# Narrow attentions of a vision transformer: values laid out by DMA through DRAM, scores in two PSUM banks, another order of the chunk

**Profile.** The page is one execution under the profiler, slowest core; times in us unless marked ns, Lnnn a source line. Parts: engine busy times, 40 slices in busy tenths (PEclk is TensorE's granted clock), DMA queues, the critical chain, the costliest instruction groups (busy, mean ns, idle before and its releaser), DMA issues. The chain is left out here.

```text
span 932.1 us, 16890 instructions
## 1 busy us (share of the span) xinstructions
PE 854.9 (92%) x6194; PEld 608.5 (65%) x6195; DVE 447.4 (48%) x903; ACT 387.8 (42%) x857; POOL 186.7 (20%) x207
## 2 busy tenths in 40 slices
PE   6899888999998799999989789999999999999997
PEld 5556656677775467777668466765687566666776
DVE  5566676777744412222268666551104566633111
ACT  2366653453542022333243864554151455532332
POOL 0610003444500134445200012220000000002232
PEclk9999999999988899999999999999999999997999
DMA  8000000000004967112150019000000211102111
GB/s 294 1 2 1 1 2 0 1 2 1 1 2 102 256 182 198 46 51 46 39 164 3 0 45 258 6 2 28 1 1 1 56 50 50 52 19 97 43 51 34
DMA packets 30638, 51.07 MB, mean 55 GB/s; under 512 B 3750, under 2 KB 23752, under 8 KB 30572
## 3 DMA queue, kind: packets, MB, share of 16 engines
q1 hardware_dynamic: 22140, 36.09, 14.0%
q0 software_dynamic: 4416, 9.84, 3.8%
q10 hardware_dynamic: 4016, 4.23, 1.4%
HBM read 43.30 MB, written 6.83 MB: 54 GB/s over the span
## 5 line engine op out<-in xcount | busy, mean ns | idle before, releaser
L79 PE MATMUL banks<-con 128*128 128x512 f32 (+1 forms) x206 | 95.1, 572 | 3.0 <-DVEq L2136 1.4
L1846 PE MATMUL banks<-moe_wu,moe_xf 96*128 x256 | 92.1, 505 | 1.6 <-ACT moe_xf L1954 0.8
L634 PE MATMUL banks<-x,a_wqkv 96*96 96x272 f32 x288 | 74.6, 397 | 0.9 <-PEq L457 0.5
L1846 PEld LDWEIGHTS banks<-moe_wu,moe_xf 96*128 96x128 f32 x256 | 47.5, 195 | 31.4 <-issue 4.8
L944 ACT ACTIVATE a_vt<-banks 102x384 f32<-102x384 f32 x96 | 41.9, 488 | 50.4 <-PE banks L710 50.1
L154 ACT ACTIVATE ln_sq<-x 96x544 f32<-96x544 f32 x32 | 21.1, 658 | 93.2 <-DVE x L146 93.2
L634 PEld LDWEIGHTS banks<-x,a_wqkv 96*96 96x96 f32 x288 | 45.4, 164 | 18.2 <-issue 3.2
L79 PEld LDWEIGHTS banks<-con 128*128 128x128 f32 x206 | 38.4, 202 | 25.9 <-issue 22.4
L2151 DVE TENSOR_TENSOR moe_hid<-banks,moe_gs 128x384 f32<-128x384 f32 x32 | 17.9, 558 | 77.6 <-PE banks L1846 77.6
L710 PE MATMUL banks<-con,a_vx 96*102 96x96 f32 x384 | 42.7, 253 | 7.4 <-ACT a_vt L944 6.1
L2008 POOL DMA_INDIRECT moe_xs<-moe_x_rows,moe_taken x32 | 31.2, 974 | 76.1 <-PE banks L1830 54.2
(11 more groups left out here) (409 smaller groups left out, 1772.2 us busy)
## 6 DMA issues: line engine op xcount, KB each, us to landing
moe_wu<-in_moe_up SPq DMA_DIRECT2D x16, 576.0 KB, 8.9
f_w<-in_f_e SPq DMA_DIRECT2D x10, 576.0 KB, 14.6
moe_wd<-in_moe_down SPq DMA_DIRECT2D x16, 288.0 KB, 9.9
patch_px<-in_patches SPq DMA_DIRECT2D x4, 768.0 KB, 9.4
f_wu<-in_f_up SPq DMA_DIRECT2D x4, 582.0 KB
f_wd<-in_f_down SPq DMA_DIRECT2D x4, 576.0 KB
f_x_rows<-f_xtok ACTq DMA_DIRECT2D x4, 384.0 KB, 3.4
a_wqkv<-in_a_wqkv SPq DMA_DIRECT2D x3, 432.0 KB, 8.3
```

The source lines that it names most:

```text
L79: self.nc.tensor.matmul(self.ps[bank][:, 0:width], self.ident, self.con[:, 0:width], start=True, stop=True)
L634: last = nc.tensor.matmul(ps[2 + m][0:HD, 0:CW], wqkv[:, a, j * D + m * HD:j * D + (m + 1) * HD], chunk(x, c)[:, a], start=a == 0, stop=a ...
L1846: last = nc.tensor.matmul(ps[2 + 2 * p + u][:, 0:BW], xf[0:KU[a], p, a], wu[0:KU[a], bass.ds(e, 1), a, u * BW:(u + 1) * BW].rearrange("p e ...
```

**Starting point.**

- time, median of 3 runs: 940.45 us
- lowest, highest: 934.12, 948.63 us
- the profiled execution: time / span: 934.18 / 932.1 us
- TensorE (PE) busy: 854.9 us, 92%
- VectorE (DVE) busy: 447.4 us, 48%
- ScalarE (ACT) busy: 387.8 us, 42%
- GpSimd (POOL) busy: 186.7 us, 20%
- mean granted TensorE clock: 0.973

**Reference program.**

```python
h = concatenate([cls_tok, tokens(x)])               # 64 x 17 x 192
h = h + L0_attn(layernorm(h))                       # a0, narrow, rms norm on each head of q and k
h = h + L0_ffn(layernorm(h))                        # wide attention g0, then 16 routed experts
h = h + L1_attn(layernorm(h)); h = h + L1_ffn(layernorm(h))
h = h + L2_attn(layernorm(h))                       # a2, narrow
h = h + L2_ffn(layernorm(h))
h = h + L3_attn(layernorm(h))                       # a3, narrow and quantum
h = h + L3_ffn(layernorm(h))
# a narrow attention:
q, k, v = split(x @ qkv_w.T + qkv_b)                # 12 heads x 16
attn = softmax(einsum('bhid,bhjd->bhij', q, k) / 4)
out = einsum('bhij,bhjd->bihd', attn, v).reshape(B, S, 192) @ proj_w.T + proj_b
# a3 adds: fid = |<s_i|s_j>|^2 of normalised 8-dim complex states, softmax(fid) @ x, mixed by sigmoid(qw)
```

**Modification.** In the three narrow attentions values are no longer projected like keys, spread and transposed. `values(c)` projects them with the tokens as the stationary operand, so that they come out token by token; ScalarE copies them to `vtok`; the sync queue stores them to a DRAM tensor (four transfers a chunk) and reads them back (six transfers a chunk, one for each head of a half, in runs of 16 floats) into the spread layout, on a `vt` that is zeroed once. `spread_values`, `turn_values` and the eviction of `vt` are gone. In the spread layout the head now runs fastest (k, h) and not slowest (h, k). Scores use banks 4 and 5 in turn. Both halves of the keys are spread by VectorE in all three stages. The orders of all engines in a chunk are rearranged, and the loads ahead are split into four parts, each issued behind the next chunk's values. The load of 97-row expert weights is split into 96 rows and one.

```diff
@@ class ClassWeights, ExpertWeights @@
+    PARTS = ((0, 1), (2, 3), (4,), (5,))
...
+    def load_part(self, sp, part):
+        if part == 0:
+            sp.dma_start(self.gw[:], self.dram["gw"]).then_inc(self.gw_in, 16)
+        for i in self.PARTS[part]:
...
-            sp.dma_start(self.wu[:, e], self.dram["up"][e]).then_inc(self.w_in[e], 16)
+            sp.dma_start(self.wu[0:HD, e], self.dram["up"][e, 0:HD]).then_inc(self.w_in[e], 16)
+            if self.rows > HD:
+                sp.dma_start(self.wu[HD:, e], self.dram["up"][e, HD:]).then_inc(self.w_in[e], 16)
@@ stage_narrow_attention @@
+        kx = sb("kx", [HD, 2, 2, IC, N * HH])
+        vtok = sb("vtok", [128, 2, 2 * D + HD])
+        vt_rows = sb("vt", [(N + 1) * HH, 2, 2 * IC, HD])
+        vt = vt_rows[0:N * HH].rearrange("p c (a i) d -> p c a i d", a=2)
+        PC = 4 * HH * N
+        p = sb("p", [128, 2, 2 * HP * N])
+        pt = sb("pt", [N * HH, 2, 4, 128])
+        mx = sb("mx", [128, 2, 2 * HP])
+        sm = sb("sm", [128, 2, 2 * HP])
+        v_rows = nc.dram_tensor(name + "_v_rows", (NC, 2 * CW + 1, HD), F32).ap()
...
+            def write_values(c):
+                rows = v_rows[c, 0:2 * CW].rearrange("(a t) d -> t a d", a=2)
+                for u in range(2):
+                    sp.wait_ge(v_taken, 2 * c + 1)
+                    sp.dma_start(rows[128 * u:128 * (u + 1)], vtok[:, c % 2, u * D:(u + 1) * D].rearrange("p (a d) -> p a d", a=2)).then_inc(v_written, 16)
+                for a in range(2):
+                    sp.wait_ge(v_taken, 2 * c + 2)
+                    sp.dma_start(rows[256:CW, a], vtok[SLOT * (a + 1) - (CW - 256):SLOT * (a + 1), c % 2, 2 * D:2 * D + HD]).then_inc(v_written, 16)
+
+            def read_values(c):
+                sp.wait_ge(v_written, 64 * (c + 1))
+                if c < 2:
+                    sp.wait_ge(vt_zero, c + 1)
+                else:
+                    sp.wait_ge(ctx_ready, GPC * (c - 1))
+                for h in range(HH):
+                    sp.dma_start(vt_rows[h::HH, c % 2, :, h * HW:(h + 1) * HW],
+                                 bass.AP(v_rows.tensor, c * (2 * CW + 1) * HD + h * HW, [[HD, N + 1], [N * HD, 2 * IC], [1, HW]])).then_inc(v_in[c % 2], 16)
+
+            sp.wait_ge(vt_zero, 1)
+            sp.dma_start(v_rows[:, 2 * CW:2 * CW + 1].rearrange("c t d -> t c d"), vt_rows[0:1, 0, 0:NC]).then_inc(v_padded, 16)
+            write_values(0)
+            sp.wait_ge(v_padded, 16)
+            read_values(0)
+            for c in range(NC):
+                if c + 1 < NC:
+                    write_values(c + 1)
+                    read_values(c + 1)
+                for w in ahead:
+                    w.load_part(sp, c)
...
+            def values(c):
+                if c in carried:
+                    pe.wait_ge(before.ready, c + 1)
+                if c >= 1:
+                    pe.wait_ge(v_taken, 2 * c)
+                if c >= 2 and quantum:
+                    pe.wait_ge(xt_taken, 2 * (c - 2) + 1)
+                elif c >= 2 and rms:
+                    pe.wait_ge(head_log, NT * (c - 1) + 2)
+                for u in range(2):
+                    for a in range(2):
+                        tokens = chunk(x, c)[:, a, 128 * u:128 * (u + 1)]
+                        nc.tensor.matmul(v_bank[:, u * D:(u + 1) * D], tokens, wqkv[:, a, 2 * D:3 * D], start=a == 0, stop=a == 1)
+                for a in range(2):
+                    tokens = chunk(x, c)[:, a, CW - SLOT:CW]
+                    for m in range(2):
+                        last = nc.tensor.matmul(v_bank[SLOT * m:SLOT * (m + 1), 2 * D:2 * D + HD], tokens,
+                                                wqkv[:, a, 2 * D + m * HD:2 * D + (m + 1) * HD], start=a == 0, stop=a == 1)
+                last.then_inc(v_proj, 1)
...
             def scores(g):
                 c = g // GPC
                 pe.wait_ge(qk_ready, NT * c + NT)
-                pe.wait_ge(k_spread, 2 * c + 2)
-                if g >= 1:
-                    pe.wait_ge(shifted, g)
+                for a in range(2):
+                    pe.wait_ge(k_spread[a], c + 1)
+                if g >= 2:
+                    pe.wait_ge(shifted, g - 1)
+                elif quantum:
+                    pe.wait_ge(s_factor if g else s_taken, 1)
+                bank = ps[4 + g % 2]
                 for i in range(GI):
                     i16 = (g % GPC) * GI + i
                     for a in range(2):
                         o = (i // 4) * HN * N + a * HH * N
-                        last = nc.tensor.matmul(ps[4][SLOT * (i % 4):SLOT * (i % 4 + 1), o:o + HH * N],
+                        last = nc.tensor.matmul(bank[SLOT * (i % 4):SLOT * (i % 4 + 1), o:o + HH * N],
                                                 q[:, c % 2, a, i16 * N:i16 * N + SLOT], kx[:, c % 2, a, i16, :],
                                                 start=True, stop=True)
...
-            def turn_values(g):
-                c = g // GPC
-                pe.wait_ge(v_spread, 2 * c + 2)
-                if quantum and g == 0:
-                    pe.wait_ge(s_factor, 1)
-                    pe.wait_ge(s_taken, 2)
-                for f in range(GI // 2):
-                    n = g * FV + f
-                    if n >= 2:
-                        pe.wait_ge(vt_evicted, n - 1)
-                    for i in range(2):
-                        for a in range(2):
-                            o = (2 * i + a) * HD
-                            last = nc.tensor.transpose(ps[5 + n % 2][0:HH * N, o:o + HD],
-                                                       vx[:, c % 2, a, (g % GPC) * GI + 2 * f + i, :], env.ident[0:HD, 0:HD])
-                    last.then_inc(vt_ready, 1)
-                if quantum:
-                    n = g * FV + FV - 1
-                    pe.wait_ge(vt_evicted, n - 1)
-                    for f in range(2):
-                        for a in range(2):
-                            o = (g * GI + 4 * f) * N
-                            last = nc.tensor.transpose(ps[5 + n % 2][0:4 * N, (2 * f + a) * HD:(2 * f + a + 1) * HD],
-                                                       x[:, a, o:o + 4 * N], env.ident[0:HD, 0:HD])
-                    last.then_inc(vt_ready, 1)
+            def turn_inputs(g):
+                if g >= 1:
+                    pe.wait_ge(xt_taken, g)
+                pe.wait_ge(v_taken, 2 * min(g // 2 + 2 + g % 2, NC))
+                for f in range(2):
+                    for a in range(2):
+                        o = (g * GI + 4 * f) * N
+                        last = nc.tensor.transpose(ps[6][0:4 * N, (2 * f + a) * HD:(2 * f + a + 1) * HD],
+                                                   x[:, a, o:o + 4 * N], env.ident[0:HD, 0:HD])
+                last.then_inc(xt_ready, 1)
...
             def weigh(g):
+                c = g // GPC
                 pe.wait_ge(pt_evicted, g + 1)
-                pe.wait_ge(vt_evicted, (g + 1) * FV)
+                if g % GPC == 0:
+                    pe.wait_ge(v_in[c % 2], 16 * HH * (c // 2 + 1))
                 if g >= 1:
...
             pe.wait_ge(w_in, 16)
             if quantum:
                 pe.wait_ge(wo_in, 32)
+            values(0)
+            if quantum:
                 states()
             project_k(0)
+            values(1)
             for c in carried:
                 before.mean(pe, c)
             if quantum:
-                env.idle_products(1, 4)
+                env.idle_products(1, 7)
                 state_norms()
             project_q(0)
             for c in carried:
@@ -810,61 +867,62 @@
             if rms:
                 head_mean_square(0)
                 head_mean_square(1)
-            for m in range(2):
-                project_v(0, m)
             if rms:
                 head_mean_square(2)
                 head_mean_square(3)
-            env.idle_products(5 if rms else 2 if before is None else 1, 4)
+            env.idle_products(5 if rms else 2 if before is None else 1, 7)
             scores(0)
             if rms:
-                env.idle_products(1, 1)
+                env.idle_products(1, 7)
+            scores(1)
             for c in range(NC):
                 more = c + 1 < NC
-                turn_values(2 * c)
-                if c >= 1:
-                    ln.mean(pe, c - 1)
-                scores(2 * c + 1)
-                turn_values(2 * c + 1)
-                if c >= 1:
-                    ln.var(pe, c - 1)
-                turn_weights(2 * c)
                 if more:
                     project_k(c + 1)
-                if not more and first_rms is not None:
+                elif first_rms is not None:
                     first_rms.mean(pe, 0)
-                elif not more:
-                    env.idle_products(1, 2)
-                weigh(2 * c)
+                else:
+                    env.idle_products(2, 2)
+                if quantum:
+                    turn_inputs(2 * c)
+                turn_weights(2 * c)
```

(114 more changed lines are left out.)

199 lines of the change are left out of this document (87 added, 112 removed).

**Outcome.** Run time went down by 3.1%.

| | before | after |
|---|---|---|
| time, median (four runs each) | 941.10 us | 909.51 us |
| lowest, highest | 934.12, 948.63 | 903.14, 914.55 |
| ratio to before, 95% interval | | 0.9685, 0.9585 to 0.9785 |
| profiled execution: time / span | 934.18 / 932.1 us | 912.47 / 910.6 us |
| mean granted TensorE clock in it | 0.973 | 0.952 |

The kernel became 3.2% faster. The ratios here, and the medians of the kernel before in the later sets, leave out runs like that of 948.63 us, in a slower state that some executions show. The predicted 918 us was 8.5 us too high, within its range. The two things to notice in the table are the time and the clock: the kernel after runs at a lower granted clock and is faster all the same.

The account below looks back on a forecast made before the run. TensorE's in-order program was taken to bound the narrow attentions. Removing value transposes saves 44 us, of which half, 22 us, was counted: about 918 us, range 896 to 944 us, with 0.56 for faster by over 2%.

Parts of the forecast that it names:

- TensorE's in-order program is the limit, VectorE and ScalarE are not: Narrow attentions: TensorE busy 14.50 of 15 us in a2, 18.07 of 20 in a0; work taken from others shortens only through waits.
- The transposes are worth 44 us, 24 groups of 1.84 us: Value transposes in the narrow attentions: each group of 16 holds TensorE 1.84 us with its eviction wait; 24 make 44 us.
- The token-wise projection costs what the old one did: Value projection on TensorE: projecting token by token should cost about what the old projection did.
- Half of the 44 us will be lost, to the chain of the softmax, more idle products and the first trip through DRAM: Narrow attentions: these three keep the saving from arriving whole; half of 44 us, 22 us, is counted.
- the period: A chunk of a2: 15 us now, near 11 us with 3.7 us a chunk gone, bringing the softmax chain closer to the limit.
- VectorE gains 13 us of key spreads: VectorE in a2: seven more key spreads at 1.845 us, some 13 us, against 43.4 us of value spreads lost.
- The rival: short reads at 52 ns a packet make weighing wait: Value reads, 3456 64-byte runs a chunk: 11 us over 16 engines, 20 or more otherwise; kernel near 960 us; slower: 0.17.
- behind the weight loads: Value reads queued after weight loads would take 20 us or more against a2's 15, so weighing waits in every chunk.

**Why the prediction was right, and where its sum was not.**

The main cause: TensorE's in-order program limits the three narrow attentions, and the change took 41.6 us out of it. That is measured as equal-clock time, the span times the mean granted clock of TensorE, which fell from 908.5 to 866.9 us; in the profiled pair 37 us of it lie in the three stages, 13, 13 and 11 us. Some 34 us are the blocks of value transposes with their evictions (18.9 us measured with 54 of 96 blocks left out, the rest at the same rate), and 11 us the second bank for scores (measured by going back to one). The two make 45, and some 3 us come back. The 14 more records of idle products (220 against 206) are one candidate: in the kernel after, 14 further ones, put into waits of a0, raised the equal-clock time by 4.9 us to 871.8 us. Neither these idle products nor the new order of the chunk was tried by itself.

Then the lower clock took some 15 us back: the same 41.6 us at the clock of before would be 42.8 us of time (41.6 / 0.972), and 908.5 / 0.972 - 866.9 / 0.956 gives 28 us. The later sets of runs bear that out: medians of about 937 us for the kernel before and 909.6 us for the one after, where the first four runs of each had given 941.1 and 909.5 us. That the time landed near the forecast is in part luck: a saving rated too high, one not priced at all and a loss not foreseen stand against each other.

- **TensorE's in-order program is the limit, VectorE and ScalarE are not.** Right. With about 17 us of VectorE's spreads left out of the kernel before, its time moved by 0.15% (ratio 0.9985), and moving six key spreads of a2 back to GpSimd in the kernel after changed the equal-clock time by under 1 us. One correction: with the transposes alone left out, busy time at them fell by 16.8 us and 8.3 us of it came back as waits, mostly for ScalarE's evictions. There ScalarE was part of the path while its busy share was 41%.
- **The transposes are worth 44 us, 24 groups of 1.84 us.** The mechanism was right, the size was too large. With 54 of the 96 blocks left out together with their evictions the equal-clock time fell by 18.9 us, 0.35 us a block and not 0.46, so 34 us for all. The missing 6 us were a wait that appeared in their place, of TensorE for VectorE's addition of the attention's result to `h` (6.0 us in a0 and a2 together).
- **The token-wise projection costs what the old one did.** Right: 24.3 us of TensorE's busy time after, against a third of the 74.6 us of all projections before, 24.9 us.
- **Scores in two banks.** The prediction gave this no price. Put back into one bank, they cost the kernel after 11 us at equal clock and 9.4 us of time, with 11.6 us of waits for VectorE's shift. That this made good what the transposes lacked is luck.
- **Half of the 44 us will be lost, to the chain of the softmax, more idle products and the first trip through DRAM.** This is the step that failed. At equal clock 41.6 of 44 us arrived, and in time 28 to 32 us, about two thirds and not half. The working misread the period: it held a chunk of a2 for 15 us long now and for 11 us then, but 15 us was the length of the window of a2 that had been read, and probably comes from there. The timeline has 18.7 us a chunk before and 14 to 15 us after, so nothing was ever asked to run at 11. In the kernel after TensorE waits 3.6 us in all between 548 and 640 us, none of it for the softmax, and in none of the three stages for values from DRAM; of the three reasons only the idle products (102.6 us busy against 95.1) show a cost.
- **What took time back in its place: TensorE's clock,** which the prediction did not look at: 0.972 before, 0.956 after. In a0 TensorE waits 6.7 us for ScalarE's head norms, 2.9 us at the longest, where the projection of values and the transposes had stood between them and the waits had been 3.1 us with 1.0 us the longest; behind the longest the clock was 0.50 for ten microseconds. With idle products in these waits a0 fell from between 103.7 and 105.7 us to 95.2 us, at a clock of 1.00, but the kernel as a whole stayed within 2 us (907.9 us). How much of the lower mean clock is a0's is not shown: two versions of the kernel before, one with part of its VectorE spreads left out and one with blocks of transposes left out, had a0 at 0.88 and 0.89 in their one profile each, and the kernel before itself 0.98.
- **VectorE gains 13 us of key spreads.** It did (17 spreads became 24, at 1.85 us). Missed was the price of the new layout: the sum over keys now strides through SBUF and takes 882 ns instead of 579 ns, 24 times, 7 us. The maximum over the same stride, read from PSUM, takes 578 ns against 575. The longer sum was off the path: with VectorE's work cut elsewhere the time hardly moved. So VectorE's busy time fell by 19.1 us where 30 had been expected, and ScalarE's by 35.9 us, more than the expected 30.
- **The rival: short reads at 52 ns a packet make weighing wait.** It did not come true. 49,504 more packets added (18.8% x 910.6 - 14.0% x 932.1) x 16 = 651 us of engine time, 13 ns each. It set 20 us of reads against a chunk of 15 us, which took 18.7 us. But its second half, "behind the weight loads", was a real danger: with all weight loads issued first, a2's first weighing waited 19.05 us, a3's 12.1 us, and the kernel took 940.86 us, about as much as before. The part of the change that splits the loads, which the prediction read and did not weigh, is what keeps its gain in time.

**What to carry to other kernels.**

Where TensorE's in-order program is the limit, take out work together with the eviction that paces it: transposes taken out alone left waits, and the kernel took 950.5 us instead of 937. Read the period of a chunk from the timeline, as the distance between two starts of the same work; the length of a window that was cut for another purpose is not it (18.7 us here, taken for 15). Compare versions by span times mean granted clock beside the time, over sets of runs: it separates what a change does (41.6 us here) from what the clock gives or takes (15 us). If data takes a detour through DRAM, look at what stands before it in the same queue: here the order of the loads alone decided between 909.5 and 940.9 us.

**What the runs showed of the hardware that was not expected.**

- Span times mean granted clock, averaged over a set of runs, agreed within 1 us from set to set (908.1, 908.9 and 908.7 us for the kernel before, 866.7 and 867.1 us for the one after), while single runs of one set differed in time by up to 13 us. Most of the spread of this kernel's time is TensorE's clock.
- A wait of TensorE of 1.6 to 1.8 us in a3 was followed by half the clock in one profile of the kernel after and by no fall in the other, and the stage took 122.6 and 117.8 us.
- Less work took more time: the kernel before without most of its value transposes had an equal-clock time 11.7 us lower and a time 13.5 us higher, with the clock at 0.947.
- Six DMA issues of strided reads with 576 runs each kept the sync queue busy for 4.7 us, 0.78 us each, twelve with half the bytes each for 9.8 us. By these figures the issue time (5 us more a chunk), more than the packets at 7 ns each (1.6 us more a chunk), was what a2 had little room for.
